# Mamba projection in a fused network: two kinds of channels per stage, in 32-row by 64-column tiles

**Trace summary.** The page is one execution under the profiler, slowest core; times in us unless marked ns, Lnnn a source line. Parts: engine busy times, 40 slices in busy tenths (PEclk is TensorE's granted clock), DMA queues, the critical chain, the costliest instruction groups (busy, mean ns, idle before and its releaser), DMA issues.

```text
span 1766.8 us, 50329 instructions
## 1 busy us (share of the span) xinstructions
PE 1615.1 (91%) x20792; PEld 743.4 (42%) x20792; DVE 940.5 (53%) x2087; ACT 881.9 (50%) x1200; POOL 519.9 (29%) x692
## 2 busy tenths in 40 slices
PE   6989999989998899899888887899999886999998
PEld 3543333334333232344677773333333432333332
DVE  3665455335666456530566674645542488555452
ACT  4335555554555344644444456455655600455554
POOL 0002223210000254601566672122323164222323
PEclk9999999998999899999899999999999898999999
DMA  6003422400000685367234331242342220232522
GB/s 262 24 21 77 85 61 59 87 24 24 0 1 36 134 154 125 67 228 290 58 124 130 101 131 61 49 89 58 63 83 49 24 24 13 56 83 56 107 56 67
DMA packets 88049, 143.25 MB, mean 81 GB/s; under 512 B 35256, under 2 KB 53816, under 8 KB 87824
## 3 DMA queue, kind: packets, MB, share of 16 engines
q1 hardware_dynamic: 87952, 142.02, 32.0%
HBM read 106.07 MB, written 25.44 MB: 74 GB/s over the span
## 4 chain that ended last, share of the span: by engine, by line
PE 42%; DVE 5%; issue 3%; POOL 2%; ACT 1%; DMA 0%; POOLq 0%; DVEq 0%; SPq 0%; ACTq 0%
PE PS L1177 13%; PE PS L1154 13%; PE PS L2369 5%; PE PS L2349 2%; DVE ARENA L2728 1%; PE PS L2343 1%; PE PS L2617 1%; PE PS L2362 1%; PE PS L2356 1%; PE PS L1125 1%; POOL ARENA L2778 1%; DVE ARENA L2742 1%; PE PS L1117 0%; PE PS L392 0%; PE PS L1109 0%
## 5 line engine op out<-in xcount | busy, mean ns | idle before, releaser
L1255 ACT ACTIVATE ARENA<-PS,W 128x1024 f32<-128x1024 f32 x384 | 408.7, 1111 | 322.8 <-PE PS L1177 217.3
L1087 POOL TENSOR_TENSOR ARENA<-ARENA 128x512 f32<-128x512 f32 x168 | 213.4, 1270 | 674.1 <-DVE ARENA L1377 674.1
L1154 PE MATMUL PS<-ARENA,W 64*128 64x512 f32 x1536 | 358.9, 605 | 4.1 <-DVE ARENA L1292 1.9
L1177 PE MATMUL PS<-ARENA,W 128*64 128x512 f32 x1536 | 350.8, 599 | 2.6 <-DVE ARENA L1377 2.6
L1377 DVE SCALAR_TENSOR_TENSOR ARENA<-PS,W,ARENA 128x512 f32<-128x512 f32 x192 | 144.2, 751 | 313.5 <-PE PS L1177 300.8
L1154 PEld LDWEIGHTS PS<-ARENA,W 64*128 64x128 f32 x1536 | 139.9, 186 | 166.1 <-issue 107.9
L1177 PEld LDWEIGHTS PS<-ARENA,W 128*64 128x64 f32 x1536 | 101.8, 136 | 240.7 <-issue 232.4
L599 POOL TENSOR_TENSOR ARENA<-ARENA 128x512 f32<-128x512 f32 x56 | 71.1, 1270 | 283.5 <-DVE ARENA L932 281.9
L2369 PE MATMUL PS<-ARENA 32*32 32x32 f32 x8448 | 104.4, 198 | 6.2 <-issue 5.9
L770 ACT ACTIVATE ARENA<-PS,W 128x1024 f32<-128x1024 f32 x64 | 68.1, 1111 | 68.9 <-PE PS L673 68.9
L2617 PE MATMUL PS<-ARENA,W 128*128 (+1 forms) x144 | 77.3, 683 | 26.9 <-DVE ARENA L2728 25.4
(11 more groups left out here) (245 smaller groups left out, 2231.3 us busy)
## 6 DMA issues: line engine op xcount, KB each, us to landing
ARENA<-scratch_g SPq DMA_DIRECT2D x64, 768.0 KB, 11.8
ARENA<-scratch_g SPq DMA_DIRECT2D x64, 256.0 KB, 5.8
W<-w_dram SPq DMA_DIRECT2D x1, 7307.5 KB, 21.0
ARENA<-XN SPq DMA_DIRECT2D x12, 512.0 KB, 3.0
ARENA<-XN SPq DMA_DIRECT2D x16, 256.0 KB, 10.9
scratch_x<-ARENA SPq DMA_DIRECT2D x8, 512.0 KB, 4.8
scratch_b<-ARENA SPq DMA_DIRECT2D x8, 512.0 KB, 3.4
scratch_z<-ARENA SPq DMA_DIRECT2D x8, 512.0 KB, 3.9
```

Source lines behind the costliest of these rows:

```text
L1087: nc.gpsimd.tensor_tensor(SUM[:, k, :], SUM[:, k, :], TMP[:, e % 2, :], ALU.add)\
L1154: last = mm(PS[:, (u % UPS) * R + r, :], w(layer + "_w1", b * 128, (b + 1) * 128, half(r)), XS[half(r), t % 2, :], start=True, stop=True)
L1177: last = mm(PS[half(r), out_of(e), :], w(layer + "_w2", b * C, (b + 1) * C), H[:, u % HS, r * T:(r + 1) * T], start=part == 0, stop=part = ...
L1255: f(H[:, u % HS, :], PS[:, at:at + R, :].rearrange("p a b -> p (a b)"), ACT.Gelu, bias=w(layer + "_b1", b, b + 1)).then_inc(e_gelu.sem, 1)
```

**Old kernel.**

| | us |
|---|---|
| median of 3 runs | 1764.13 (1760.71 to 1766.21) |
| the profiled execution, its own time | 1768.9 |
| its span in the trace | 1766.8 |
| TensorE busy in the span | 1615.1 (91%) |
| ScalarE busy | 881.9 (50%) |
| VectorE busy | 940.5 (53%) |
| projection, first to last of its 320 matmul instructions | 749.9 to 824.4 |
| activations of L2029, first start to last end | 761.0 to 827.8 |
| first work of the scan's block | 832.1 |

**Task.**

```python
zxbcdt = u @ W_in                       # W_in: 8 x (16 z + 16 x + 16 b + 16 c + 2 dt), for each group
z = zxbcdt[..., :DIN]
xBC = zxbcdt[..., DIN:DIN + CONV_CH]
dt = softplus(zxbcdt[..., -NH:] + dt_bias)
conv = conv1d(xBC, conv_w, left padding DCONV - 1 = 2, one filter of 3 taps for each channel)
xBC = silu(conv + conv_b)
...
y = y.reshape(b, l, DIN) * silu(z)
```

**Change tried.** Kinds are made two at a time, as pairs (x, b) and (z, c). A stage is now one pair and one half h of the positions; it fills four banks: kind j of the pair, image r, in bank 4h + 2j + r. The two halves h thus alternate between banks 0 to 3 and 4 to 7. Each 64 by 128 matrix is replaced by its two diagonal blocks of 32 rows and 64 columns; the off-diagonal blocks, which are zero, are no longer multiplied. The second kind of a pair puts its blocks into the opposite half of the output partitions, so that the eight products of one tap have eight different tiles, and its store puts the halves back in place. OUT has eight buffers instead of four; a store carries both images (1 MB), or, for the second kind, is two stores of 64 partitions and two images. The input products of the first stage no longer wait for the dt bias step (m_rate), the scaled weights are made by three VectorE operations, and some scratch tiles share memory. An activation still covers 128 partitions by 1024 values, but now two images by 512 positions.

```diff
+        WC_LAST = IDLE_ROOM.take(TAPS, P)
...
-            OUT, WC = a.take(4, S), a.take(3 * TAPS, P)
+            OUT = a.take(8, S)
...
+            REST, TAIL, EAC = ABS, EXPA, LN1
+            WC = [a.take(TAPS, P), a.take(TAPS, P), WC_LAST]
...
-            KINDS = (1, 2, 0, 3)
-            NK, NU = len(KINDS), len(KINDS) * R
+            PAIRS = ((1, 2), (0, 3))
+            NU = len(PAIRS) * R * 2
+            STORED = (16, 32)
...
-                        for u, k in enumerate(KINDS):
-                            for r in range(R):
-                                n = u * R + r
-                                sp.wait_ge(m_silu.sem, m_silu.at(q * NU + (n + 1)))
-                                sp.dma_start(scratch[k][q * R + r], OUT[:, n % 4, :]).then_inc(m_stored[n % 4].sem, 16)
+                        for u in range(4):
+                            pair, j = divmod(u, 2)
+                            sp.wait_ge(m_silu.sem, m_silu.at(q * NU + pair * 4 + 3 + j))
+                            images = scratch[PAIRS[pair][j]][q * R:(q + 1) * R].rearrange("r p s -> p r s")
+                            if j == 0:
+                                sp.dma_start(images, OUT[:, u * R:(u + 1) * R, :]).then_inc(m_stored[u].sem, 16)
+                            else:
+                                for four in range(2):
+                                    sp.dma_start(images[half(four)], OUT[half(1 - four), u * R:(u + 1) * R, :])\
+                                        .then_inc(m_stored[u].sem, 16)
...
+                    def project(q, pair, h):
+                        for tap in range(TAPS - 1, -1, -1):
+                            back = TAPS - 1 - tap
+                            skip = back if h == 0 else 0
+                            for j, k in enumerate(PAIRS[pair]):
+                                if k == 0 and tap < TAPS - 1:
+                                    continue
+                                for r in range(R):
+                                    for four in range(2):
+                                        rows = slice((r * 2 + four) * P // 4, (r * 2 + four + 1) * P // 4)
+                                        ours = slice(four * C, (four + 1) * C)
+                                        wt = WC[k - 1][rows, tap, ours] if k else \
+                                            w("m_win", four * C, (four + 1) * C, rows)
+                                        last = mm(PS[half(four ^ j), 4 * h + 2 * j + r, skip:], wt,
+                                                  XN[rows, q * S + h * T + skip - back:q * S + (h + 1) * T - back],
+                                                  start=tap == TAPS - 1, stop=k == 0 or tap == 0)
+                        last.then_inc(m_proj.sem, 1)
...
-                    pe.wait_ge(m_rate.sem, m_rate.at(1))
-                    pe.wait_ge(m_conv.sem, m_conv.at(1))
+                    pe.wait_ge(m_conv.sem, m_conv.at(3))
                     for q in range(Q):
-                        for u, k in enumerate(KINDS):
...
-                            if q or u > 1:
-                                pe.wait_ge(m_silu.sem, m_silu.at(q * NU + (u - 1) * R))
-                            for tap in taps:
-                                back = TAPS - 1 - tap
-                                for h in range(2):
-                                    skip = back if h == 0 else 0
-                                    for r in range(R):
-                                        wt = WC[half(r), (k - 1) * TAPS + tap, :] if k else \
-                                            w("m_win", 0, P, half(r))
-                                        last = mm(PS[:, 4 * (u % 2) + 2 * r + h, skip:], wt,
-                                                  XN[half(r), q * S + h * T + skip - back:q * S + (h + 1) * T - back],
-                                                  start=tap == TAPS - 1, stop=tap == taps[-1])
-                            last.then_inc(m_proj.sem, 1)
-                    pe.wait_ge(m_silu.sem, m_silu.at(Q * NU - 3))
+                        for pair in range(len(PAIRS)):
+                            for h in range(2):
+                                n = (q * len(PAIRS) + pair) * 2 + h
+                                if n == 1:
+                                    vacated(pe, 6)
+                                    vacated(pe, 7)
+                                    pe.wait_ge(m_rate.sem, m_rate.at(1))
+                                if n > 1:
+                                    pe.wait_ge(m_silu.sem, m_silu.at((n - 1) * 2))
+                                project(q, pair, h)
+                    pe.wait_ge(m_silu.sem, m_silu.at(Q * NU - 2))
                     fill(0, 6)
...
-                    with act.Fori(0, Q) as q:
-                        for u, k in enumerate(KINDS):
-                            for r in range(R):
...
-                                act.wait_ge(m_stored[n % 4].sem, m_stored[n % 4].at((q * (NU // 4) + n // 4) * 16))
...
-                                f(OUT[:, n % 4, :], PS[:, at:at + 2, :].rearrange("p a b -> p (a b)"), ACT.Silu,
-                                  bias=w("m_cb", k - 1, k) if k else 0.0).then_inc(m_silu.sem, 1)
+                    for q in range(Q):
+                        for pair in range(len(PAIRS)):
+                            for h in range(2):
+                                act.wait_ge(m_proj.sem, m_proj.at((q * len(PAIRS) + pair) * 2 + h + 1))
+                                for j, k in enumerate(PAIRS[pair]):
+                                    u = pair * 2 + j
+                                    if q and h == 0:
+                                        act.wait_ge(m_stored[u].sem, m_stored[u].at(q * STORED[j]))
+                                    f(OUT[:, u * R:(u + 1) * R, h * T:(h + 1) * T], PS[:, 4 * h + 2 * j:4 * h + 2 * j + 2, :],
+                                      ACT.Silu, bias=w("m_cb", k - 1, k) if k else 0.0).then_inc(m_silu.sem, 1)
```

More of the change, by code:

```diff
@@ L1909, in mamba_project @@
             a = Arena()
-            OUT, WC = a.take(4, S), a.take(3 * TAPS, P)
+            OUT = a.take(8, S)
             ABS, EXPA, LN1, POS, A = a.take(S), a.take(S), a.take(S), a.take(S), a.take(1)
-            DT, ACC_DT, RESET, TAIL, EAC = a.take(S), a.take(S), a.take(S), a.take(S), a.take(S)
-            REST, ENDS = a.take(S), a.take(NCH)
+            DT, ACC_DT, RESET, ENDS = a.take(S), a.take(S), a.take(S), a.take(NCH)
+            REST, TAIL, EAC = ABS, EXPA, LN1
+            WC = [a.take(TAPS, P), a.take(TAPS, P), WC_LAST]
             PART = a.take(PARTS, S // 2).rearrange("p k s -> p (k s)").bitcast(BF16)\
@@ L1953, in _ @@
                             for k in range(4):
-                                sp.wait_ge(m_stored[k].sem, m_stored[k].at(NU // 4 * 16))
+                                sp.wait_ge(m_stored[k].sem, m_stored[k].at(STORED[k % 2]))
                             load_xbc(sp, 0)
@@ L1957, in _ @@
                     for k in range(4):
-                        sp.wait_ge(m_stored[k].sem, m_stored[k].at(Q * NU // 4 * 16))
+                        sp.wait_ge(m_stored[k].sem, m_stored[k].at(Q * STORED[k % 2]))
                 @block.gpsimd
@@ L1977, in _ @@
                     last.then_inc(m_dt.sem, 1)
-                    for bank in (0, 1, 2, 3, 6, 7):
+                    def project(q, pair, h):
[15 more added lines that the diff above has]
+                        last.then_inc(m_proj.sem, 1)
@@ L1980, in _ @@
+                    for bank in range(4):
                         vacated(pe, bank)
-                    pe.wait_ge(m_rate.sem, m_rate.at(1))
-                    pe.wait_ge(m_conv.sem, m_conv.at(1))
+                    pe.wait_ge(m_conv.sem, m_conv.at(3))
                     for q in range(Q):
-                        for u, k in enumerate(KINDS):
-                            taps = range(TAPS - 1, -1, -1) if k else (TAPS - 1,)
-                            if q or u > 1:
-                                pe.wait_ge(m_silu.sem, m_silu.at(q * NU + (u - 1) * R))
-                            for tap in taps:
-                                back = TAPS - 1 - tap
-                                for h in range(2):
-                                    skip = back if h == 0 else 0
-                                    for r in range(R):
-                                        wt = WC[half(r), (k - 1) * TAPS + tap, :] if k else \
-                                            w("m_win", 0, P, half(r))
-                                        last = mm(PS[:, 4 * (u % 2) + 2 * r + h, skip:], wt,
-                                                  XN[half(r), q * S + h * T + skip - back:q * S + (h + 1) * T - back],
-                                                  start=tap == TAPS - 1, stop=tap == taps[-1])
-                            last.then_inc(m_proj.sem, 1)
@@ L2019, in _ @@
                     act.preload_act_table(ACT.Silu)
-                    with act.Fori(0, Q) as q:
```

(15 more changed lines are left out.)

**After the run.** Change in run time: +0.96%.

| | before | after |
|---|---|---|
| median, us | 1763.94 (8 runs) | 1780.81 (8 runs) |
| ratio to before, 95% interval | | 1.0096 (1.0081 to 1.0111) |
| span of the profiled execution | 1766.8 | 1780.1 |
| first SiLU activation | 761.0 | 760.3 |
| first work of the scan's block | 832.1 | 844.5 |

The kernel is slower by 1%, about 17 us. The two traced executions are 13.3 us apart, and nearly all of that lies between the first SiLU and the scan's first work, 13.1 us more; what follows takes the same time to 1 us. The traced execution before was 5 us above its median, and these two traces do not place the other 4 us of the 17.

What follows compares the result with a forecast made beforehand. Stores were to become the bound once TensorE was faster: 50 us of DMA work plus 5 at the ends, 0.95 busy from near 764, ends near 822 instead of 832, gaining 10 us: 1754 us, between 1739 and 1762.

Steps and rivals of the forecast that it cites:

- TensorE's price at full clock: In the projection, eight tiles run at once, a stage costs about 2.6 us, and TensorE ends at 800 instead of 824.
- The price of the bytes: Projection stores keep 55 us of DMA transfers, since no bytes go away; slower half-partition stores would only lessen the 10 us gain.
- The busy share of 0.95: DMA engines, 0.86, 0.69 and 0.91 busy before, reach 0.95, so stores begun near 764 end near 822, not 832.
- The named way to a slower kernel: TensorE waits for stores, stays at 1.2 GHz, a stage costs 5.2 us: 1776 us; given little, slower overall 0.06.

**Why the prediction was wrong.**

The prediction was 1754 us, faster; the kernel took 1780.8 us against 1763.9.

**TensorE's price at full clock held.** The step said that eight tiles of 32 rows and 64 columns run at once and that a stage of one pair and one half costs about 2.6 us. Two stages measured 5.5 us. By the prediction's estimate this frees some 24 us. The Trainium skill ("TensorEngine Tiling (Array Packing)", Key Properties) says that different tiles can run weight loads and matmuls in parallel; the trace agrees. The same page of the Trainium skill (Restrictions and Gotchas) says that different row tiles cannot access one PSUM bank at the same time. Here two row tiles write opposite halves of one bank, and the 5.5 us for 96 instructions show no cost of it; for this pattern the measurement decides.

**The price of the bytes did not hold, and this is the main cause.** The prediction kept the DMA work at 55 us, "none of these bytes goes away", and named half-partition stores only as something that could make the gain less. It took the busy share from full stores and left their shape out. Exchanging the halves of b and c cuts each of their stores into two of 64 partitions, and while these move one after the other the rate is about 200 GB/s instead of 400: the first megabyte of b took 4.9 us where 2.6 would do. At that price the 8 MB of b and c cost an estimated 18 us more of DMA time, on the resource that the same prediction had named as the coming bound. It is a high estimate, as in the last quarter, with all stores issued one behind another, the rate was 303 to 442 GB/s from 829 to 842 us. With the same stores cut by image instead, so that each covers all 128 partitions (the halves of b and c are then not put back), the kernel took 1768.6 us, 12 us less at the same number of stores and bytes. With nothing but the half-partition cut added to the kernel before, it took 1770.9 us against 1764.5; there the cut also meant 16 more stores to issue, whose share is not known. The shape of these stores is thus shown to make most of the loss, and the cut is enough to make the old kernel slower.

Why a half is slow: the Trainium skill ("SBUF — State Buffer", Door 1: The DMA port swizzle) says that partitions 0 to 63, or 64 to 127, reach only 8 of the 16 ports that DMA uses. The traces agree with that reading: half stores one after the other run near 200 GB/s, and where both halves were issued together from two queues, b's megabyte took 3.4 us with rates up to 404. The ports themselves are in no trace, so the reason stays a reading. By the 218 GB/s that the same page of the Trainium skill gives for 64 partitions, a megabyte would take an estimated 4.8 us; b's took 4.9. Within it three slices stand at 295 GB/s, above that figure, and whether the two halves overlapped there the trace does not show.

**The busy share of 0.95 did not hold either.** The prediction read the shares 0.86, 0.69 and 0.91 as slack that a faster TensorE would fill. Part of it was another bound: in this stretch SyncE issues stores and 27 small loads for the scan in one order, about 3 to 4 us for each group of four or five, and in the meantime the DMA engines run dry, with a busy share of 1 to 3 tenths in the holes. In the changed kernel with full-partition stores the engines were still only 0.75 busy from 785 to 805 us, and the stretch from the first SiLU to the scan took 75.6 us, not the 60 or so forecast. With these full-partition stores moved to ScalarE's queue the share there was 0.97 and the stretch 60.8 us. Even then, with the halves still not put back, the time was 1763.0 us, level with the kernel before (ratio 0.9996, 0.9979 to 1.0012). The scan then waited 6.5 us for its own load of c, which was issued 5.2 us ahead of the block where it had been 21.3 us, and its first matmul came 11.0 us into the block instead of 5.4. The prediction had ended its sum at the end of the stores and never asked what the scan waits for next.

What made the full-partition version 4 us slower than the kernel before is only partly told: its first store starts 3.1 us after the first SiLU instead of 1.1, as a store needs both halves of the positions. The rest was not tried apart. Candidates are the one buffer for each kind, the 1 MB stores, and TensorE's lower clock, which is told next.

**The named way to a slower kernel was not the one.** The prediction's way was that TensorE, waiting for stores, stays at 1.2 GHz and becomes the bound. The granted clock did fall, to 0.74 of full in 785 to 805 us, and TensorE did wait for ScalarE, which waited for stores. But ScalarE waited only 8.5 us for TensorE and 29.1 us for stores: the low clock went with the waiting and was not the bound. With full-partition stores on ScalarE's queue the clock in that window was 1.00. Yet the low clock was not free, and the prediction left out its simplest case, the wait for the first SiLU. After that wait of 10.6 us the next 64 instructions took 7.4 us, at a granted clock of 0.73 from 762.4 to 770 us, where 64 such instructions at full clock took 5.4, and ScalarE waited 2.9 us for them; from 795 to 803.3 us 64 took 8.1 us at 0.66, and ScalarE waited 3.5 us.

**What to carry to other kernels.**

When a change makes one engine faster and rests on a transfer, price the transfer by its new shape, above all by which partitions it covers, from a row with that shape; bytes alone are not enough. Before you count idle DMA time as slack, look at it in slices below a microsecond and beside the issuing queue: holes that line up with small issues may be that queue's bound and not room for the faster engine, and stores moved to another queue show which. And end the sum at the first work of the next block that needs the data, not at the last store.

**What the runs showed of the hardware that was not expected.**

- Stores of 64 partitions by 4 KB rows, one half after the other, moved at about 164 to 317 GB/s; stores of 128 partitions with rows of the same size at about 400. Both kept the DMA engines mostly 7 to 9 tenths busy or more, so the busy share alone does not tell them apart. With full and half stores queued one behind another, the rate was 303 to 442 GB/s for 13 us.
- Two such halves in flight together from two queues took 3.4 us for the megabyte, against 4.9 us one after the other from one queue; this is one case.
- 96 fp32 matmul instructions in eight tiles of 32 by 64 took 5.5 us, 0.057 us each, where 72 instructions in two tiles of 64 by 128 took 15.72 us, 0.218 each: nearly four times the instructions in the same time, each in a tile of a quarter of the area.
